# A two-layer retention block with a feed-forward network: the first projection split around the second half of the output projection, and GpSimd's bias add placed behind the gate

## The chip, the core and the metric

The kernel runs on one core of one Trainium2 chip. A core has TensorE (PE, matrix products, written to PSUM; the load of a stationary operand, PEld, is listed apart), VectorE (DVE), ScalarE (ACT), GpSimd (POOL) and SyncE (SP, which here only starts transfers). The engines run their own instruction lists and wait for each other by semaphores. The metric is device time in microseconds (us), the median of several runs. The kernel before: 781.55 us, median of 3 runs (780.99 to 783.78).

## The reference, cut to what matters

The input x has 8 sequences of 1024 tokens and width 128. With plain layer norms inside and around:

```
def forward(x):                        # twice (LAYERS = 2)
    p = layer_norm(x, g1, b1) @ proj_w + proj_b
    q, k, v, xo = split(p, 4)          # 16 heads of 8
    scores = (q @ k.T) * D             # D: decay gamma^(n-m), causal
    ret = (scores @ v) * silu(xo)
    x = x + ret @ reto_w + reto_b
    h = layer_norm(x, g2, b2)
    x = x + gelu(h @ ffn1_w + ffn1_b) @ ffn2_w + ffn2_b
    ...
x = x + layer_norm(forward(layernorm(x)))
y = layernorm(x) @ sign(weights).T * scale + bias
x = x + clip(y, -100, 100)
```

Everything is float32.

## The kernel before, in words

The 8 sequences are two streams of 4. The 1024 tokens are walked in 8 steps of 128, so one step of one stream is 4 tiles of 128 tokens by 128 columns, and the decay between steps is carried in `state`. A step has four phases: layer 0 of both streams, layer 1 of both streams. `play` is one turn: it does the retention part of the next phase `r` and the feed-forward part of the present phase `f`, interleaved by hand. There are 31 turns with both, and they are called here by the phase of `f` in the step, turn 0 to turn 3. In turns 1 and 3 the closing work of a stream is added (`fin` and `tail`: the last norms, the sign product, clip, add, store); 13 of the turns with both parts have a `tail`. Nothing plans the order at run time: each engine has its list, in the order in which `play` writes it.

What matters here is the end of a turn and the start of the next one.

On PE, the first projection has four outputs in the four banks R[0] to R[3] (query, key, value, gate input). To reach float32 precision each is the sum of three matmuls of 128x512: `high_passes` (L311, L312) multiply two halves of the weight by the rounded input `z1_h`, and `low_pass` (L315) multiplies the weight by the remainder `z1_l`. At the end of a turn PE runs `scores(3)` (L457), the first half of the output projection (`output_projection(0)`, L510 into F2), `retention(2)` (L486), `earlier_tiles(3)` (L472), the transposes of the next phase's normed input (`z1_transposes`, L319), `retention(3)` (L486), the second half of the output projection (L510 into R[3]), and all three passes of output 0 of the next phase's projection. The next turn begins with outputs 2, 1 and 3, in turns with a tail with `z4_transposes` ahead of output 3; then come the sums for the state (L424), the transposes of the second norm (`z2_transposes`, L319 into F2) and the feed-forward products.

On DVE the same stretch is: the gate (`gates`, L1003), `apply_gates(0)` (L1043), the mask of the last scores (`mask_whole(3)`, L1016), `add_retention(r, 0)` (L913, which waits for the output projection's first half and for GpSimd's bias add), statistics of that half, `apply_gates(1)` (L1043), `pair_shifted(r, 0)` (L787), `low_part` (L816, which makes `z1_l`); then, in the next turn, `add_retention` of the second half (L913), its statistics, and `second_normalise` (L781), which makes Z2 for `z2_transposes`. ScalarE rounds the transposed input into `z1_h` (`z1_high`, L585). GpSimd takes inverse roots (L1153), adds the bias of the output projection to the residual (`first_bias`, L1149 on X), prepares the next input (`input_copy`, L1149 on XRB) and does clip and last add of the output (L1205, L1208).

Of the kernel before, what the change touches and what calls it, by code (L numbers as in the profile page):

```python
# [8 lines left out]
P = 128  # L9
# [90 lines left out]
def retention_ffn(nc, x, columns, rows, consts, proj_w, reto_w, ffn1_w, ffn2_w, sign_w, out):  # L100
# [3 lines left out]
    with ExitStack() as ctx:  # L104
# [190 lines left out]
        def _(pe):  # L295
# [14 lines left out]
            def high_passes(dst, w_h, w_l, z_h):  # L310
                nc.tensor.matmul(dst, w_h, z_h, start=True, stop=False)  # L311
                nc.tensor.matmul(dst, w_l, z_h, start=False, stop=False)  # L312

            def low_pass(dst, w_h, z_l):
                return nc.tensor.matmul(dst, w_h, z_l, start=False, stop=True)  # L315
# [11 lines left out]
                    pe.wait_ge(gelu_ok, r.count(HC, -HC))  # L327
                transposes(F[1], Z1).then_inc(z1_t, 1)

            def project(r, n):  # L330

                if n == 0:
                    pe.wait_ge(z1_hok, r.count(1, 1))
                    if r.past():
                        pe.wait_ge(masked, r.count(MASKS, 0))
                        pe.wait_ge(copied, r.count(COPIES, 0))
                elif n == OUTS - 1 and r.past():
                    pe.wait_ge(res1, r.count(2, 0))

                w = slice(n * P, (n + 1) * P)  # L340
                high_passes(R[n], wp_h[:, r.layer, w], wp_l[:, r.layer, w], z1_h[:, :])
                if n == 0:
                    pe.wait_ge(z1_lok, r.count(1, 1))
                low_pass(R[n], wp_h[:, r.layer, w], z1_l[:, :]).then_inc(projected, 1)

            def z4_transposes(tail):

# [28 lines left out]
            def play(s, has_r, has_f, fin, lst, tail):  # L376
# [84 lines left out]
                def earlier_tiles(t):  # L461

                    if t == 0:
                        pe.wait_ge(vt_ok, r.count(1, 1))
                        if r.past(PHASES):
                            pe.wait_ge(state_ok, r.count(1, 1 - PHASES))
                    if t == PAIR and has_f:
                        pe.wait_ge(res2, f.count(2, 1))
                    dst = (RET, F[0])[t // PAIR]
                    opens = t % PAIR == 0  # L470
                    for g in range(QUAD):
                        nc.tensor.matmul(dst[quad(g), t * P:(t + 1) * P], state[quad(g), ly, st, t, :],  # L472
                                         qd[quad(g), t, :], start=opens, stop=False, skip_group_check=True)
# [29 lines left out]
                def output_projection(h):  # L503

                    pe.wait_ge(gated_ok, r.count(2, h + 1))
                    if h == 0 and has_f:
                        pe.wait_ge(res2, f.count(2, 2))
                    dst = (F2, R[OUTS - 1])[h]
                    for t in range(h * PAIR, (h + 1) * PAIR):
                        mm = nc.tensor.matmul(dst[:, t * P:(t + 1) * P], gated[:, t, :], wo[:, ly, :],  # L510
                                              start=True, stop=True, skip_group_check=True)
                    mm.then_inc(reto_done, 1)

                if has_r:
                    project(r, 2)
                    project(r, 1)
                if tail is not None:
                    z4_transposes(tail)
                if has_r:
                    project(r, 3)  # L520
                if has_r and has_f:
                    whole_sums()
                if has_f:
# [26 lines left out]
                if has_r:  # L550
                    scores(2)
                    earlier_tiles(0)
                    earlier_tiles(1)
                    earlier_tiles(2)
                    retention(0)
                    retention(1)
                    scores(3)
                    output_projection(0)
                    retention(2)
                    earlier_tiles(3)  # L560
                    if tail is not None:
                        pe.wait_ge(yb_ok, tail.group(1, 1))
                    if not r.final:
                        z1_transposes(r.after(1))
                    retention(3)
                    output_projection(1)
                    if not r.final:
                        project(r.after(1), 0)


            pe.wait_ge(first_params, FIRST_PARAMS_IN)
# [2 lines left out]
            mm.then_inc(prep_pe, 1)  # L574
            z1_transposes(Turn(0, 0))
            pe.wait_ge(prep, PREP_W)
            project(Turn(0, 0), 0)
            run(pe, play)
            ending()

# [174 lines left out]
        def _(dve):  # L755
# [58 lines left out]
            def low_part(r, dst, src, high, sem_h, sem_l):  # L814
                dve.wait_ge(sem_h, r.count(1, 1))
                nc.vector.tensor_tensor(dst[:, :], src[:, :], high[:, :].bitcast(F32), ALU.subtract).then_inc(sem_l, 1)  # L816
# [88 lines left out]
            def play(s, has_r, has_f, fin, lst, tail):  # L905
# [18 lines left out]
                def pair_shifted(n, h):  # L924
                    dve.wait_ge(ln2, n.count(6, 3 * h + 2))
                    pair = both(h)
                    shifted(vv2[:, pair], mv2[:, pair, :]).then_inc(ln2, 1)
# [171 lines left out]
                if has_r:  # L1099
                    gates()  # L1100
                    apply_gates(0)
                    mask_whole(3)
                    dve.wait_ge(xb1, r.count(1, 1))
                    add_retention(r, 0)
                    pair_sums(r, 0)
                    pair_moments(r, 0)
                    apply_gates(1)
                    pair_shifted(r, 0)
                    if not r.final:
                        dve.wait_ge(projected, r.count(OUTS, OUTS))  # L1110
                        low_part(r.after(1), z1_l, F[1], z1_h, z1_hok, z1_lok)

            first_norm(Turn(0, 0))

# [32 lines left out]
        def _(pool):  # L1147
# [42 lines left out]
            def play(s, has_r, has_f, fin, lst, tail):  # L1190
                r, f = s.after(1), s

                def residual_input():

                    pool.wait_ge(y3_ok, fin.group(1, 1))
                    add_row(YG, Y3, ROW_LG, ALU.mult).then_inc(yg_ok, 1)
                    pool.wait_ge(yg_ok, fin.group(1, 1))
                    pool.wait_ge(xrb_ok, fin.group(1, 1))
                    nc.gpsimd.tensor_tensor(U3[fin.stream][:, :, :], YG[:, :, :], XRB[fin.stream][:, :, :],
                                            ALU.add).then_inc(u3_ok, 1)  # L1200

                def output():
                    pool.wait_ge(yb_ok, tail.group(1, 1))
                    carry_wait()
                    nc.gpsimd.tensor_scalar(YC[:, :, :], YB[:, :, :], CLIP, -CLIP, ALU.min, ALU.max).then_inc(yc_ok, 1)  # L1205
                    pool.wait_ge(yc_ok, tail.group(1, 1))
                    pool.wait_ge(stored[tail.stream], tail.step(16, 16))
                    nc.gpsimd.tensor_tensor(OUT[tail.stream][:, :, :], YC[:, :, :], U3[tail.stream][:, :, :],  # L1208
                                            ALU.add).then_inc(out_ok, 1)

                if has_f:
                    for h in range(TILES // PAIR):
                        pair = slice(h * PAIR, (h + 1) * PAIR)
                        inverse_root(rs2[:, pair], vv2[:, pair], ln2, f.count(6, 3 * h + 3), rs2_ok)
                    pool.wait_ge(z2_ok, f.count(2, 2))
                    add_row(X[f.stream], X[f.stream], ROW_F2B + f.layer).then_inc(xb2, 1)
                if has_r and has_f:

                    pool.wait_ge(sum_out, f.count(1, 1))
                    nc.gpsimd.tensor_tensor(state[:, f.layer, f.stream, :, :], state_sum[:, :, :],  # L1220
                                            over_tiles(con[:, C_SM:C_SM + CHUNK]), ALU.mult).then_inc(state_ok, 1)
                if tail is not None and not has_r:
                    output()
                if fin is not None:
                    inverse_root(rs3[:, :], vv3[:, :], ln3, fin.group(4, 4), rs3_ok)
                if fin is not None and has_f:
                    residual_input()
                if has_f and not has_r:
                    inverse_root(rs4[:, :], vv4[:, :], ln4, fin.group(4, 4), rs4_ok)
                if lst is not None:  # L1230
                    inverse_root(rs4[:, :], vv4[:, :], ln4, lst.group(4, 4), rs4_ok)
                if has_r:
                    first_bias(r)
                if has_r and not r.final:
                    first_root(r.after(1))
                if fin is not None and not fin.last_time:
                    input_copy(fin.after(2))
                if tail is not None and has_r:
                    output()
# [75 lines left out]
```

## Time and profile before

| | |
|---|---|
| median of 3 runs | 781.55 us |
| the profiled execution's own time | 781.13 us |
| its span, first to last instruction | 779.3 us |
| PE busy | 718.9 us, 92% of the span |
| PEld busy | 611.2 us, 78% |
| DVE busy | 624.0 us, 80% |
| ACT busy | 502.7 us, 65% |
| POOL busy | 332.4 us, 43% |
| chain that ended last, by engine | PE 77%, DVE 15%, issue 4%, ACT 2% |

The profile is of one execution. "Busy" is the sum of an engine's instructions. The difference between the span and the execution's own time, 1.8 us, lies around the instructions. PE is busy nearly all the time, so what it still waits for is to be read from the waits, and the order within a turn from the timeline.

### The profile page before, as it was taken

To read this page: it belongs to the slowest core of one execution; us is meant where nothing else is said; L and a number is where in the kernel's file an instruction comes from. 1 tells how busy PE (TensorE), PEld (TensorE's weight loads), DVE (VectorE), ACT (ScalarE), POOL (GpSimd) and SP (SyncE) were. 2 spreads that over 40 slices of the span, in tenths; PEclk is the share of its full clock that TensorE was granted. 3 is DMA by queue.
4 is the path that set the end of the run, shared out by engine and by line. 5 is a ranking of instruction groups with operands and counts; after the bars stand their busy time and mean duration, and the time that the engine had idled before them with its cause. 6 is when DMAs were issued, how large, how long until landed. Compare 5 with 4: busy or idle time off the path is not lost.

```text
span 779.3 us, 31087 instructions
## 1 busy us (share of the span) xinstructions
PE 718.9 (92%) x12992; PEld 611.2 (78%) x12992; DVE 624.0 (80%) x2229; ACT 502.7 (65%) x947; POOL 332.4 (43%) x390
## 2 busy tenths in 40 slices
PE   4799999999999999999999999999999999999984
PEld 3688788878887788887888888887888778888763
DVE  4777778888888888888888888888887888888866
ACT  3576677667776577765766767665777657776630
POOL 5422225353362635434362542635345263634432
PEclk9799999999999999999999999999999999999996
DMA  5010000010010100101010010101001010010000
GB/s 165 2 30 2 3 3 3 3 29 3 3 30 2 29 3 3 30 2 30 2 30 3 3 28 3 31 3 30 3 2 30 3 29 3 3 30 2 16 15 27
DMA packets 19483, 13.06 MB, mean 17 GB/s; under 512 B 784, under 2 KB 18576, under 8 KB 19344
## 3 DMA queue, kind: packets, MB, share of 16 engines
q1 hardware_dynamic: 17616, 9.49, 4.2%
q8 instruction: 103, 1.69, 0.9%
q10 hardware_dynamic: 1728, 1.59, 0.6%
q14 instruction: 36, 0.29, 0.1%
HBM read 6.88 MB, written 4.19 MB: 14 GB/s over the span
## 4 chain that ended last, share of the span: by engine, by line
PE 77%; DVE 15%; issue 4%; ACT 2%; POOL 1%; DMA 1%; POOLq 0%; DVEq 0%; ACTq 0%
PE F L498 15%; PE R L457 12%; PE F L486 6%; PE F L319 6%; PE F L311 5%; PE R L315 4%; PE R L311 4%; PE R L312 4%; PE F L315 4%; PE F L312 4%; DVE gated L1043 3%; PE R L510 3%; DVE gate L1003 3%; PE F L510 3%; DVE Z L781 2%
## 5 line engine op out<-in xcount | busy, mean ns | idle before, releaser
L1153 POOL TENSOR_TENSOR rs<-vv,power 128x4 f32<-128x4 f32 (+1 forms) x144 | 130.1, 904 | 389.9 <-DVE vv L787 368.2
L1016 DVE TENSOR_TENSOR S<-R,con 128x256 f32<-128x256 f32 (+1 forms) x224 | 126.1, 569 | 50.7 <-PE R L457 44.8
L457 PEld LDWEIGHTS R<-qd,kx 32*128 32x128 f32 x4096 | 127.6, 188 | 33.1 <-DVE S L1016 14.2
L457 PE MATMUL R<-qd,kx 32*128 32x128 f32 (+3 forms) x4096 | 141.6, 275 | 5.0 <-DVE S L1016 3.9
L679 ACT ACTIVATE S<-R 128x384 f32<-128x384 f32 x192 | 91.6, 492 | 67.7 <-PE R L457 59.5
L498 PE MATMUL F<-w,hid 128*128 128x128 f32 x992 | 119.0, 278 | 0.0
L498 PEld LDWEIGHTS F<-w,hid 128*128 128x128 f32 x992 | 113.1, 192 | 1.2
L1149 POOL TENSOR_TENSOR X<-X,row 128x512 f32<-128x512 f32 x64 | 81.8, 1278 | 23.0 <-DVE Z L781 23.0
L585 ACT ACTIVATE z_h<-F 128x512 fp32r<-128x512 f32 x64 | 38.3, 599 | 82.2 <-PE F L319 82.2
L703 ACT ACTIVATE hid<-F,f1bias 128x512 f32<-128x512 f32 x128 | 84.4, 686 | 3.7 <-PE F L315 2.7
L690 ACT COPY vx<-vb 32x512 f32<-32x512 f32 x128 | 78.3, 612 | 1.1
L621 ACT ACTIVATE v_in<-R,pbias 128x512 f32<-128x512 f32 x32 | 22.1, 689 | 64.2 <-PE R L315 64.2
L319 PE MATMUL F<-con,Z 128*128 128x128 f32 x318 | 52.9, 289 | 10.4 <-DVE Z L781 8.4
L311 PE MATMUL F<-z_h,w_h 128*128 128x512 f32 x128 | 57.3, 448 | 1.3 <-ACT hid L703 1.0
L311 PE MATMUL R<-z_h,wp_h 128*128 128x512 f32 x128 | 55.1, 431 | 0.8 <-ACT z_h L585 0.8
L315 PE MATMUL R<-z_l,wp_h 128*128 128x512 f32 x128 | 51.3, 401 | 0.0
L312 PE MATMUL R<-z_h,wp_l 128*128 128x512 f32 x128 | 51.2, 400 | 0.0
L319 PEld LDWEIGHTS F<-con,Z 128*128 128x128 f32 x318 | 35.0, 143 | 20.6 <-issue 10.5
L312 PE MATMUL F<-z_h,w_l 128*128 128x512 f32 x128 | 50.5, 394 | 0.0
L989 DVE TENSOR_SCALAR kx<-kd,con 128x256 f32<-128x256 f32 x160 | 50.3, 382 | 0.0
L759 DVE BATCH_NORM_STATS2 st<-X 128x6 f32<-128x128 f32 x192 | 46.2, 282 | 3.8
L816 DVE TENSOR_TENSOR z_l<-F,z_h 128x512 fp32r<-128x512 f32 x64 | 44.0, 687 | 6.5 <-ACT z_h L585 6.5
(118 smaller groups left out, 1419.3 us busy)
## 6 DMA issues: line engine op xcount, KB each, us to landing
xin<-x_dram SPq DMA_DIRECT2D x16, 256.0 KB, 3.2
out_dram<-OUT SPq DMA_DIRECT2D x15, 256.0 KB, 2.4
w<-ffn_w_dram ACTq DMA_DIRECT2D x2, 512.0 KB, 7.8
wp<-proj_w_dram ACTq DMA_DIRECT2D x1, 512.0 KB, 5.5
row<-rows_dram SPq DMA_DIRECT2D x1, 512.0 KB, 10.0
con<-consts_dram SPq DMA_DIRECT2D x1, 370.0 KB, 5.5
out_dram<-OUT SPq DMA_DIRECT2D x2, 128.0 KB, 1.8
wo_in<-reto_w_dram SPq DMA_DIRECT2D x1, 128.0 KB, 6.6
```

The lines of the kernel that those rows point to most:

```text
L311: nc.tensor.matmul(dst, w_h, z_h, start=True, stop=False)
L312: nc.tensor.matmul(dst, w_l, z_h, start=False, stop=False)
L315: return nc.tensor.matmul(dst, w_h, z_l, start=False, stop=True)
L319: last = nc.tensor.transpose(dst[:, t * P:(t + 1) * P], src[:, t, :], ident)
L457: mm = nc.tensor.matmul(window(R[g][:, 0:S_TILE], c), kx[quad(g), t * CHUNKS + c, :, :], queries, start=True, stop=True, skip_group_check= ...
L498: mm = nc.tensor.matmul(dst[:, t * P:(t + 1) * P], hid[:, c, t, :], w2[:, fly, c, :], start=(c == 0), stop=(c == HC - 1), skip_group_check ...
L679: nc.scalar.activation(S[t][:, banks, S_DIAG:], RB[:, banks, S_DIAG:S_TILE], ACT.Copy).then_inc(copied, 1)
L690: ins = nc.scalar.copy(dst, src)
L703: nc.scalar.activation(hid[:, n, :, :], by_tile(F[n % 2][:, :]), ACT.Gelu, bias=f1bias[:, fly * HC + n:fly * HC + n + 1]).then_inc(gelu_ok, 1)
L1016: nc.vector.tensor_tensor(S[t][:, banks, 0:n], RB[:, banks, 0:n], causal, ALU.mult).then_inc(masked, 1)
L1149: return nc.gpsimd.tensor_tensor(dst[:, :, :], a[:, :, :], over_tiles(row[:, n, :]), op)
L1153: nc.gpsimd.tensor_tensor(dst, src, power[:, 0:dst.shape[1]], ALU.pow).then_inc(done, 1)
```

## The change

Four edits, all of order. On PE `project` is cut into `project_high` and `project_low`. The high passes of output 0 stand ahead of the second half of the output projection, between it and `retention(3)`; its low pass stands in the next turn, behind the high passes of output 2. The first half of the output projection stands behind `retention(2)` and `earlier_tiles(3)`. On DVE `low_part` stands ahead of `pair_shifted(r, 0)`. On GpSimd, in the turns with `fin`, `first_bias` stands behind `first_root` and waits for the gate.

```
-            def project(r, n):
+            def project_high(r, n):
 ...
                 high_passes(R[n], wp_h[:, r.layer, w], wp_l[:, r.layer, w], z1_h[:, :])
+
+            def project_low(r, n):
                 if n == 0:
                     pe.wait_ge(z1_lok, r.count(1, 1))
-                low_pass(R[n], wp_h[:, r.layer, w], z1_l[:, :]).then_inc(projected, 1)
+                low_pass(R[n], wp_h[:, r.layer, n * P:(n + 1) * P], z1_l[:, :]).then_inc(projected, 1)
 ...
                 if has_r:
-                    project(r, 2)
-                    project(r, 1)
+                    project_high(r, 2)
+                    project_low(r, 0)
+                    project_low(r, 2)
+                    project_high(r, 1)
+                    project_low(r, 1)
                 if tail is not None:
                     z4_transposes(tail)
                 if has_r:
-                    project(r, 3)
+                    project_high(r, 3)
+                    project_low(r, 3)
 ...
                     scores(3)
-                    output_projection(0)
                     retention(2)
                     earlier_tiles(3)
+                    output_projection(0)
                     if tail is not None:
                         pe.wait_ge(yb_ok, tail.group(1, 1))
                     if not r.final:
                         z1_transposes(r.after(1))
                     retention(3)
+                    if not r.final:
+                        project_high(r.after(1), 0)
                     output_projection(1)
-                    if not r.final:
-                        project(r.after(1), 0)
 ...
                     apply_gates(1)
-                    pair_shifted(r, 0)
                     if not r.final:
                         dve.wait_ge(projected, r.count(OUTS, OUTS))
                         low_part(r.after(1), z1_l, F[1], z1_h, z1_hok, z1_lok)
+                    pair_shifted(r, 0)
 ...
-                if has_r:
+                if has_r and fin is None:
                     first_bias(r)
                 if has_r and not r.final:
                     first_root(r.after(1))
+                if has_r and fin is not None:
+                    pool.wait_ge(gate_ok, r.count(1, 1))
+                    first_bias(r)
```

PE behind the last block of scores, any turn with both parts (R scores, F and RET the retention, `gated` and `wo` the output projection, Z the normed input), before:

```order
L457 MATMUL R<-qd,kx 128x32 x4
L510 MATMUL F<-wo,gated 128x128 x2
L486 MATMUL F<-S,vx 32x128 x4
L486 MATMUL F<-S,vx 32x96 x4
L486 MATMUL F<-S,vx 32x64 x4
L486 MATMUL F<-S,vx 32x32 x4
L472 MATMUL F<-qd,state 32x128 x4
L319 MATMUL F<-con,Z 128x128 x4
```

PE at the same place, now:

```order
L459 MATMUL R<-qd,kx 128x32 x4
L488 MATMUL F<-S,vx 32x128 x4
L488 MATMUL F<-S,vx 32x96 x4
L488 MATMUL F<-S,vx 32x64 x4
L488 MATMUL F<-S,vx 32x32 x4
L474 MATMUL F<-qd,state 32x128 x4
L512 MATMUL F<-wo,gated 128x128 x2
L319 MATMUL F<-con,Z 128x128 x4
```

The first half of the output projection (L510, now L512) has moved behind one `retention` and one `earlier_tiles`.

PE from the end of the last `retention` into the next turn (z_h, z_l the input's rounded part and remainder, wp_h, wp_l the weight's), before:

```order
L486 MATMUL F<-S,vx 32x32 x4
L510 MATMUL R<-wo,gated 128x128 x2
L311 MATMUL R<-z_h,wp_h 128x512
L312 MATMUL R<-z_h,wp_l 128x512
L315 MATMUL R<-z_l,wp_h 128x512
L311 MATMUL R<-z_h,wp_h 128x512
L312 MATMUL R<-z_h,wp_l 128x512
L315 MATMUL R<-z_l,wp_h 128x512
```

PE at the same place, now:

```order
L488 MATMUL F<-S,vx 32x32 x4
L311 MATMUL R<-z_h,wp_h 128x512
L312 MATMUL R<-z_h,wp_l 128x512
L512 MATMUL R<-wo,gated 128x128 x2
L311 MATMUL R<-z_h,wp_h 128x512
L312 MATMUL R<-z_h,wp_l 128x512
L315 MATMUL R<-z_l,wp_h 128x512 x2
```

Two passes of 128x512 have moved ahead of the output projection's second half, and the low pass of output 0 behind the high passes of output 2. The number of matmuls is the same.

GpSimd in a turn with a tail (a turn 1; y and u the closing norms, X the residual, rs and nm roots and shifts, XRB the next input, the semaphores in brackets), before:

```order
L1149 TENSOR_TENSOR YG<-Y,row 128x512 [waits y3_ok]
L1199 TENSOR_TENSOR U<-YG,XRB 128x512 [waits xrb_ok,yg_ok]
L1149 TENSOR_TENSOR X<-X,row 128x512 [waits z1_ok]
L1153 TENSOR_TENSOR rs<-vv,power 128x4 [waits ln1,z1_ok]
L1170 TENSOR_TENSOR nm<-minus,rs 128x4 [waits rs1_ok]
L1149 TENSOR_TENSOR XRB<-xin,row 128x512 [waits u3_ok,x_in1]
```

GpSimd at the same place, now:

```order
L1155 TENSOR_TENSOR YG<-Y,row 128x512 [waits y3_ok]
L1205 TENSOR_TENSOR U<-YG,XRB 128x512 [waits xrb_ok,yg_ok]
L1159 TENSOR_TENSOR rs<-vv,power 128x4 [waits ln1,z1_ok]
L1176 TENSOR_TENSOR nm<-minus,rs 128x4 [waits rs1_ok]
L1155 TENSOR_TENSOR X<-X,row 128x512 [waits z1_ok,gate_ok]
L1155 TENSOR_TENSOR XRB<-xin,row 128x512 [waits u3_ok,x_in1]
```

The add on X has moved behind the root and the shift, and it, with all that follows on GpSimd, now waits for DVE's gate.

## Rows read from the trace of the kernel before

**Rows 1.** The list of waits: engine, line, releaser: us in total, times, longest.
```profile
PE R L510 <- DVE gated L1043: 17.7, 32, 0.6
DVE gated L1043 <- PE F L486: 16.2, 31, 0.6
...
PE F L510 <- DVE gated L1043: 11.8, 16, 1.4
```

**Rows 2.** Timeline of PE (start, length, line, operands, [idle before]), turn 1 into turn 2.
```profile
447.94 0.71 PE L510 MATMUL F<-wo,gated 128*128 128x128 f32 x4 [1.36 <-DVE gated L1043]
448.58 0.76 PE L486 MATMUL F<-S,vx 128*32 128x128 f32 x32
...
449.62 0.66 PE L319 MATMUL F<-con,Z 128*128 128x128 f32 x4
...
451.52 0.71 PE L510 MATMUL R<-wo,gated 128*128 128x128 f32 x4 [0.55 <-DVE gated L1043]
451.99 0.48 PE L311 MATMUL R<-z_h,wp_h 128*128 128x512 f32 x1
452.31 0.39 PE L312 MATMUL R<-z_h,wp_l 128*128 128x512 f32 x1
452.54 0.39 PE L315 MATMUL R<-z_l,wp_h 128*128 128x512 f32 x1
```

**Rows 3.** Timeline, all engines, the same turn 1: GpSimd against DVE.
```profile
442.85 1.27 POOL L1149 TENSOR_TENSOR X<-X,row 128x512 f32<-128x512 f32 x1
442.91 1.22 DVE L790 TENSOR_SCALAR minus<-mv 128x4 f32<-128x4 f32 x1
...
445.60 1.27 POOL L1149 TENSOR_TENSOR XRB<-xin,row 128x512 f32<-128x512 f32 x1
...
445.75 1.67 DVE L1003 SCALAR_TENSOR_TENSOR gate<-th,xo_in 128x512 f32<-128x512 f32 x1 [0.29 <-ACT th L644]
```

**Rows 4.** Timeline, all engines, the same stretch of a turn 3.
```profile
399.81 0.70 DVE L1003 SCALAR_TENSOR_TENSOR gate<-th,xo_in 128x512 f32<-128x512 f32 x1
...
401.24 1.49 DVE L1016 TENSOR_TENSOR S<-R,con 128x1280 f32<-128x1280 f32 x1 [0.26 <-PE R L457]
...
401.61 1.28 POOL L1149 TENSOR_TENSOR XRB<-xin,row 128x512 f32<-128x512 f32 x1
...
403.71 1.27 POOL L1208 TENSOR_TENSOR OUT<-YC,U 128x512 f32<-128x512 f32 x1
...
404.55 0.45 DVE L787 TENSOR_SCALAR vv<-mv 128x2 f32<-128x2 f32 x1
```

**Rows 5.** Timeline, all engines, end of turn 1 and start of turn 2.
```profile
450.31 0.60 ACT L585 ACTIVATE z_h<-F 128x512 fp32r<-128x512 f32 x1 [2.98 <-PE F L319]
...
451.39 0.16 DVE L787 TENSOR_SCALAR vv<-mv 128x2 f32<-128x2 f32 x1
...
452.27 0.42 DVE L913 TENSOR_TENSOR X<-R,X 128x256 f32<-128x256 f32 x1
...
454.55 0.60 DVE L781 TENSOR_SCALAR Z<-X,mv,rs 128x128 f32<-128x128 f32 x2 [0.33 <-POOL rs L1153]
454.63 0.40 PE L315 MATMUL R<-z_l,wp_h 128*128 128x512 f32 x1
...
454.96 0.46 PE L424 MATMUL F<-vt,kt 128*32 128x32 f32 x32
...
455.35 0.66 PE L319 MATMUL F<-con,Z 128*128 128x128 f32 x4
...
456.67 0.69 DVE L816 TENSOR_TENSOR z_l<-F,z_h 128x512 fp32r<-128x512 f32 x1
...
457.73 0.63 PE L315 MATMUL F<-z_l,w_h 128*128 128x512 f32 x2
```

**Rows 6.** Timeline, all engines, start of a turn 1, with the tail's transposes.
```profile
429.96 0.60 DVE L781 TENSOR_SCALAR Z<-X,mv,rs 128x128 f32<-128x128 f32 x2 [0.33 <-POOL rs L1153]
...
431.19 0.66 PE L319 MATMUL F<-con,Z 128*128 128x128 f32 x4
```

More of the change, by code:

```diff
@@ L576, in _ @@
             pe.wait_ge(prep, PREP_W)
-            project(Turn(0, 0), 0)
+            project_high(Turn(0, 0), 0)
             run(pe, play)
```

## The prediction

> **What bounds the kernel now.** I read the page first: PE is busy for 92% of the span and the chain that ended last runs for 77% through PE, so the end is set by PE's own list and by what PE still waits for. The list of waits comes next. In it PE has two waits that come back, both for DVE's `gated` and both at the output projection [rows 1]: 17.7 us ahead of its second half, in 32 turns, and 11.8 us ahead of its first half, in 16. Together that is 29.5 us, 3.8% of the time, and it is the most that the change can take out. The timeline then shows what stands around each. The second half starts 0.55 us behind the end of `retention(3)`, since DVE must see that end, multiply by the gate and signal back [rows 2]. The first half waits 1.36 us in a turn 1 [rows 2]; there the same timeline shows DVE held up twice by GpSimd: a 128x4 scaling of 1.22 us that starts 0.06 us into GpSimd's bias add, and a gate of 1.67 us that starts 0.15 us into GpSimd's XRB [rows 3]. In a turn 3 the gate has 0.70 us [rows 4].
>
> **First half of the output projection, later.** It goes behind `retention(2)` and `earlier_tiles(3)`, which have 449.62 - 448.58 = 1.04 us of PE work that does not need the gate [rows 2]. A wait of up to 1.04 us is covered by that alone. The wait of 1.36 us shrinks to 0.3 by it, and the GpSimd edit takes the rest: with the bias add out of the way the scaling no longer runs into it (up to 0.9 us; the span of 1.22 us ends with the add), and with XRB queued behind the gate the gate has 0.70 instead of 1.67 us. So the 11.8 us go: **-11.8**. What is late next is `add_retention(r, 0)`, which follows the first half and starts some 0.25 us later (1.04 us less the waits and the time that DVE's long mask took anyway, in turn 3 until 402.73 [rows 4]); behind it stand that half's statistics and then `apply_gates(1)`. DVE sits idle ahead of that for PE, 16.2 us in 31 turns [rows 1], 0.5 us each, so I cost it at nothing; if the cover fails it is 0.1 to 0.2 us a turn, and it falls into the time in which PE now has two passes to do.
>
> **High passes of output 0, earlier.** They need `z1_h`. In turn 1 it is done at 450.31 + 0.60 = 450.91, and `retention(3)` is done at 451.52 - 0.55 = 450.97 [rows 2, 5], so they start at once, with little to spare. Their cost start to start is 452.54 - 451.99 = 0.55 us, exactly the wait; but the change from these passes to a plain float32 product costs more than a step between passes, 454.96 - 454.63 = 0.33 against 452.54 - 452.31 = 0.23 [rows 2, 5]. The second half would then start about 0.10 us later than now. Behind it two passes are gone, 2 x 0.23 = 0.46. PE is ahead by 0.46 - 0.10 = 0.36 us a turn. The bounds: with no delay and the whole wait used, 0.55; with the delay and nothing given back later, -0.10.
>
> **What is late next.** The chain from the second half to `z2_transposes` does not move with PE: the projection's second half, then `add_retention` 0.75 us behind its start (451.52 to 452.27 [rows 2, 5]), statistics, an inverse root on GpSimd, and the last Z2 tiles, ready at 454.55 + 0.60 = 455.15. All this comes 0.10 us later with the second half, so 455.25. PE takes the first two tiles at 455.35 and the last two about 0.2 us on (my estimate, half of the four), 455.57 [rows 5]. With 0.06 us allowed for the signal, the last two can come at most 0.26 us earlier. Next comes the low pass of the feed-forward product at 457.73, behind a z_l that ends at 456.67 + 0.69 = 457.36 on a DVE that has no gap since Z2; with the same 0.10 and 0.06 that is 457.52, so 0.21 [rows 5]. I take 0.2 in a turn that starts without the tail's transposes. Where these lie ahead of `z2_transposes` there is room: Z2 is ready at 430.56 and PE arrives at 431.19, 0.63 us later [rows 6], and the full 0.36 stays.
>
> There are 31 turns in which a next projection follows. 13 of the turns that follow have a tail: 13 x 0.36 = 4.7. The other 18: 18 x 0.2 = 3.6. Together **-8.3**, of the 17.7 that stand in the list.
>
> **The low pass of output 0, and DVE's order.** The low pass now stands behind two more passes and the second half, so its input has about 1 us more; `low_part` comes sooner too, since it no longer queues behind `pair_shifted` (0.16 us, 0.45 where GpSimd's output add holds it [rows 4, 5]). `pair_shifted` itself comes 0.7 us later; the root of it is needed only with the second half's statistics, more than 1 us on. Both at nothing. Query, key and value outputs end in the same order as before.
>
> **GpSimd behind the gate.** The bias add must be done before `add_retention(r, 0)`. In turn 3 the gate ends at 400.51, the add of 1.27 us would end near 401.9, and DVE is at its long mask until 402.73 [rows 3, 4], so 0.8 us are spare: nothing. Behind the add stand XRB, the clip and the output's add, which take 403.71 + 1.27 - 401.61 = 3.37 us [rows 4]. They would end near 405.25, 0.3 later than now, just when `pair_shifted` comes up on DVE in its new place. On how long DVE can be held there the Trainium skill (SBUF — State Buffer, "Who interferes with whom") speaks against the change: the port pair of DVE and GpSimd is an exclusive lock for the whole instruction, and whoever comes second waits it out. The trace has 0.29 us of such a hold at this place (0.45 less 0.16). By the page's rule it could be the whole 1.27 us of the output add, in 13 turns, and the sum would be 773.6. The row's hold hits nothing that DVE needs at once, since `add_retention` waits for the second half anyway, so I take 0.
>
> **Sum.** 781.13 (the profiled execution) - 11.8 - 8.3 = 761.0. The median of the runs is 0.4 above the profiled time, so the forecast is 761 us.
>
> **Rivals.**
> More stays than I think. If the second half is not delayed and no chain behind it binds, each turn keeps 0.46 us: 31 x 0.46 = 14.3, and 781.1 - 11.8 - 14.3 = 755.0; with the full 0.55 it is 752. For it: the 0.10 is one read of one step. Against it: Z2 has only 0.4 us of room [rows 5].
> The Z2 chain takes it all. The high passes go into the gap, but PE then waits at `z2_transposes` for what it gained: 781.1 - 11.8 = 769.3, and with the second half 0.10 late in each turn 772.4. For it: every number of the chain is within a few tenths. Against it: the 0.63 us of the turns with a tail.
> The output's add holds `pair_shifted` in full: it ends near 405.25, when `pair_shifted` comes, and 1.27 us of hold less some 0.3 that DVE has to spare [rows 4] in 13 turns is 12.6 us: 773.6. For it: the two meet within 0.1 us. Against it: to be held in full DVE must come just behind the add's start, not at its end.
> The change does not do what it says: the first half waited for DVE, and PE now waits those 11.8 us at `retention(3)`, for the long mask that DVE does behind the gate, while the Z2 chain takes back the high passes: 781.1, no change. Against it: in turn 3 the mask starts after a wait for PE [rows 4].
> **Slower.** In the 13 turns with a tail everything on GpSimd from the bias add on hangs on the gate. If its end comes d later than 405.25, `pair_shifted` holds DVE, `add_retention` of the second half stands behind it, and the turn that follows, which has no room, is late by d - 0.3. It eats the whole gain from 13 x (d - 0.3) = 20.1, so from d = 1.85; at d = 2.5 the time is 761 + 28.6 = 789.6. Against it: the same four operations have 0.3 us of hold today.
>
> **How the numbers follow.** The forecast, 757 to 766: 0.58. More stays, 752 to 757: 0.15. The chain takes it, 766 to 772: 0.15. The output's add holds DVE, 772 to 777: 0.04. No change, within 0.5% (about what a measurement of this kernel can tell from none): 0.04. Slower: 0.04. So faster 0.92, same 0.04, slower 0.04. The range 753 to 772 leaves out the last three cases (0.12) and the lower edge of the second (0.03), under 2 in 10.
>
> **What would show it.** Right: the wait of PE for `gated` at the first half is gone and no gate is above 0.8 us; ahead of the second half PE has two passes and a gap under 0.1 us; `z2_transposes` shows a new wait for Z of 0.1 to 0.2 us in turns without a tail and none in the others; turn 1 is as long as turn 3. Wrong: a wait at `retention(3)` for the long mask or at the high passes for `z_h`, a `pair_shifted` of over 0.5 us, or a wait for Z above 0.3 us in turns with a tail.

## The result, and the profile after

| | before | after |
|---|---|---|
| median, us | 781.48 (780.99 to 783.78, 4 runs) | 753.18 (752.49 to 754.62, 4 runs) |
| ratio, 95% interval | | 0.9634 (0.9618 to 0.965) |
| profiled execution, its span | 781.13, 779.3 | 752.49, 750.7 |

The kernel is 28.3 us faster; 20.1 us were forecast. By the two profiled executions it is 28.6 against 20.1, so 8.5 us are to be explained beside what was foreseen.

The page of after, part 1 and the shares by engine of part 4:

```profile
PE 719.2 (96%) x12992; PEld 606.3 (81%) x12992; DVE 607.8 (81%) x2229; ACT 501.0 (67%) x947; POOL 328.1 (44%) x390
...
PE 93%; DVE 3%; issue 1%; DMA 1%; ACT 0%; POOL 0%; POOLq 0%; DVEq 0%; ACTq 0%
```

PE's busy time is as before, 719.2 against 718.9 us, with as many matmuls; what went is idle time. The chain that ended last ran 77% through PE and 15% through DVE; now it is 93% and 3%. The list of waits of after answers to [rows 1]:

```profile
POOL X L1155 <- DVE gate L1009: 12.8, 12, 1.4
...
PEld R L512 <- DVE gated L1049: 10.3, 32, 1.1
...
PEld F L315 <- DVE z_l L822: 4.3, 19, 0.2
```

Neither of PE's two waits for `gated` is left at the top. The weight load (PEld) of the second half still waits for `gated`, but beside the two passes that PE now runs. The wait of 12.8 us is the new one of the bias add for the gate. The last line is new and small: the weight load of the feed-forward low pass waits for `z_l`.

The timeline of after, all engines, from a turn 1 into a turn 2, answers to [rows 2, 5]:

```profile
433.55 0.76 PE L488 MATMUL F<-S,vx 128*32 128x128 f32 x32
...
434.25 1.28 POOL L1214 TENSOR_TENSOR OUT<-YC,U 128x512 f32<-128x512 f32 x1
...
434.31 0.50 PE L311 MATMUL R<-z_h,wp_h 128*128 128x512 f32 x1
...
434.65 0.40 PE L312 MATMUL R<-z_h,wp_l 128*128 128x512 f32 x1
434.75 0.68 DVE L822 TENSOR_TENSOR z_l<-F,z_h 128x512 fp32r<-128x512 f32 x1
...
434.89 0.71 PE L512 MATMUL R<-wo,gated 128*128 128x128 f32 x4
...
435.35 0.20 DVE L793 TENSOR_SCALAR vv<-mv 128x2 f32<-128x2 f32 x1
...
435.64 0.42 DVE L919 TENSOR_TENSOR X<-R,X 128x256 f32<-128x256 f32 x1
...
438.24 0.78 PE L319 MATMUL F<-con,Z 128*128 128x128 f32 x4
...
438.85 0.60 PE L319 MATMUL RET<-con,v_in 128*128 128x128 f32 x4
```

`retention(3)` is followed at once by two passes (434.31, 434.65) and these by the second half (434.89), without a gap. In before `retention(3)` stood here:

```profile
450.21 0.76 PE L486 MATMUL F<-S,vx 128*32 128x128 f32 x32
```

From the start of `retention(3)` to that of the second half it was 451.52 - 450.21 = 1.31 us [rows 2] and is 434.89 - 433.55 = 1.34 us. `pair_shifted` (DVE, 435.35, 0.20) now stands behind `low_part` (434.75), and GpSimd's output add (434.25 to 435.53) is nearly done when it comes.

The gate and the bias add in that turn 1, from the timelines of DVE and of GpSimd, answer to [rows 3]:

```profile
430.14 0.69 DVE L1009 SCALAR_TENSOR_TENSOR gate<-th,xo_in 128x512 f32<-128x512 f32 x1
```

```profile
430.91 1.29 POOL L1155 TENSOR_TENSOR X<-X,row 128x512 f32<-128x512 f32 x1 [1.39 <-DVE gate L1009]
```

The gate has 0.69 us instead of 1.67, and the add starts 0.08 us behind it.

To see where the time went I measured turns, from the start of one second half (L510 or L512 into R) to that of the next. From PE's timeline of before, and then of after, the two starts around one turn 3:

```profile
381.52 0.71 PE L510 MATMUL R<-wo,gated 128*128 128x128 f32 x4 [0.55 <-DVE gated L1043]
...
404.69 0.71 PE L510 MATMUL R<-wo,gated 128*128 128x128 f32 x4 [0.55 <-DVE gated L1043]
```

```profile
368.30 0.71 PE L512 MATMUL R<-wo,gated 128*128 128x128 f32 x4
...
390.90 0.71 PE L512 MATMUL R<-wo,gated 128*128 128x128 f32 x4
```

That is 404.69 - 381.52 = 23.17 us before and 390.90 - 368.30 = 22.60 after. The same was done for all turns, with the first five left out (they have no tail yet). 48 of the 52 turns lie within some 0.05 us of this table; the others are 22.30 (a turn 0) and 21.42 (the last, a turn 2) before, and 21.66 and 21.50 (turn 2s) after:

| us | turn 0 | turn 1 | turn 2 | turn 3 | four turns |
|---|---|---|---|---|---|
| before | 22.23 | 24.61 | 22.01 | 23.17 | 92.02 |
| after | 21.43 | 22.58 | 21.44 | 22.59 | 88.04 |
| gain | 0.80 | 2.03 | 0.57 | 0.58 | 3.98 |
| gain as forecast | 0.46 | 1.72 | 0.20 | 0.36 | 2.74 |

The forecast's row has 0.36 in turns 1 and 3 and 0.2 in turns 0 and 2 for the high passes, and the listed waits of 1.36 and 0.26 us at the first half in turns 1 and 0. What is missing is 1.24 us in four turns, between 0.2 and 0.4 in each. So no single turn was misjudged, and the experiments had to look for something that all turns have.

### The profile page after: what moved, and what is told of

The parts are those of the page before. It is cut to its first block, busy times and chain, and to the rows that moved or that the text cites. A ratio compares the mean times of both kernels' runs of the same rounds, so it can differ in the third digit from the quotient of the medians.

```text
span 750.7 us, 31101 instructions
## 1 busy us (share of the span) xinstructions
PE 719.2 (96%) x12992; PEld 606.3 (81%) x12992; DVE 607.8 (81%) x2229; ACT 501.0 (67%) x947; POOL 328.1 (44%) x390
## 4 chain that ended last, share of the span: by engine, by line
PE 93%; DVE 3%; issue 1%; DMA 1%; ACT 0%; POOL 0%; POOLq 0%; DVEq 0%; ACTq 0%
PE R L459 18%; PE F L500 16%; PE F L488 6%; PE F L319 5%; PE RET L488 5%; PE F L311 5%; PE R L311 5%; PE F L315 4%; PE F L312 4%; PE R L315 4%; PE R L312 4%; PE F L512 3%; PE RET L474 2%; PE F L474 2%; PE R L512 2%; PE RET L319 2%
## 5 line engine op out<-in xcount | busy, mean ns | idle before, releaser
L1159 POOL TENSOR_TENSOR rs<-vv,power 128x4 f32<-128x4 f32 (+1 forms) x144 | 127.5, 885 | 352.7 <-DVE vv L793 331.0
L319 PE MATMUL F<-con,Z 128*128 128x128 f32 x318 | 53.1, 287 | 10.3 <-DVE Z L787 8.4
L311 PE MATMUL R<-z_h,wp_h 128*128 128x512 f32 x128 | 58.2, 455 | 0.8 <-ACT z_h L591 0.8
L319 PEld LDWEIGHTS F<-con,Z 128*128 128x128 f32 x318 | 36.3, 143 | 16.7 <-DVE Z L787 4.8
L488 PE MATMUL F<-S,vx 128*32 128x128 f32 (+3 forms) x2048 | 49.4, 236 | 0.1
L488 PEld LDWEIGHTS F<-S,vx 128*32 128x32 f32 x2048 | 42.0, 109 | 6.9 <-issue 5.4
```

The costliest lines, as they stand in the source:

```text
L319: last = nc.tensor.transpose(dst[:, t * P:(t + 1) * P], src[:, t, :], ident)
L488: mm = nc.tensor.matmul(dst[quad(g), t * P + c * CHUNK:(t + 1) * P].rearrange("p (b n) -> p b n", n=CHUNK), vx[:, t, c, g, :], window(S[t] ...
L1159: nc.gpsimd.tensor_tensor(dst, src, power[:, 0:dst.shape[1]], ALU.pow).then_inc(done, 1)
```

## The experiments

Two theories stood at the start. S: the missing time is the cost of passing between products that use the whole 128x128 array and products with 32-wide tiles; the first half, a full product, stood alone among 32-wide ones and now stands beside the full transposes (`z1_transposes`, L319), which saves such passages in every turn. W: it is a wait somewhere that the forecast left out or priced too low. Each edit below is against the kernel it names. Brackets behind a time hold its lowest and highest run, brackets behind a ratio to before its 95% interval. The kernel before was measured again beside them: 781.96 us beside the first four, 783.12 beside the last four. Turns are listed from turn 0 to turn 3, each by the usual length of its kind.

**The first half alone** (against before).

```
                     scores(3)
-                    output_projection(0)
                     retention(2)
                     earlier_tiles(3)
+                    output_projection(0)
```

> The kernel before with one edit of the change: the first half of the output projection behind retention(2) and earlier_tiles(3). Theory S (tile shapes: TensorE pays some 0.08 us each time its list goes between products with a full 128x128 stationary tile and products with 32-wide tiles, and beside the transposes the first half saves two such passages, 0.16 us a turn): turn 1 gains 0.87 (its first half's wait, up to the point where retention(3) waits for the long mask), turn 0 gains 0.26 + 0.16, turn 2 gains 0.16 + 0.16, turn 3 gains 0.16, 12.8 us in all: 768.7. Theory W (only the waits for the gate go, and the extra gain of the change comes from the high passes): no passage saved, 9.3 us: 772.2. By S turn 3, which had no wait at the first half, is 0.16 us shorter; by W it stays at 23.17.

Measured: 771.53 us, 0.9864 (0.9851 to 0.9877). Turns: 21.88, 23.88, 21.71, 23.06. The total fell between the two, nearer W, and for that reason says little; the turns say more. Turn 3, which had no wait at the first half, gained 0.11 us, and that is S. Turn 1 gained only 0.73 instead of 1.36: the list of waits of this kernel has the wait at the second half grown, and two small ones, at the first half and at the retention behind it.

```profile
PE R L510 <- DVE gated L1043: 19.9, 32, 1.0
...
PE F L510 <- DVE gated L1043: 2.3, 7, 0.3
...
PE F L486 <- DVE S L1016: 1.7, 7, 0.2
```

So in a turn 1 the move by itself covers about half of the wait; the rest stays at the first half (0.3 us), at the mask (0.2) and at the second half, which waits 0.68 us in a turn 1 and 0.55 before. The 1.0 us of the list is that of the last second half of the run.

**The high passes alone, with DVE's order** (after, with the first half and GpSimd's add back).

```
                     scores(3)
+                    output_projection(0)
                     retention(2)
                     earlier_tiles(3)
-                    output_projection(0)
 ...
-                if has_r and fin is None:
+                if has_r:
                     first_bias(r)
 ...
-                if has_r and fin is not None:
-                    pool.wait_ge(gate_ok, r.count(1, 1))
-                    first_bias(r)
```

> The change without the move of the first half and without GpSimd's edit: high passes ahead of the second half, low pass later, low_part ahead of pair_shifted. S: 0.44 us in the 13 turns whose next one has a tail, 0.25 in the other 18, where PE then waits 0.1 to 0.2 us for Z2 and for the second norm's remainder: 10.2 us, 771.3. W: the whole wait of 0.55 us stays gained in 31 turns, 17 us: 764.5.

Measured: 774.75 us (769.18 to 777.3), 0.9891 (0.9859 to 0.9924). Turns 21.90, 24.17, 21.72, 22.70, so 0.33, 0.44, 0.29 and 0.47 less than before. The turns are the finding: the high passes give 0.46 us, not 0.36, in turns 1 and 3, and 0.3, not 0.2, in the others. DVE's order is in this kernel too, and its share was not taken apart. The total is above both expectations because three of the seven turn 1s of the profiled execution took 25.6 us instead of 24.17. Why is seen in the windows over one of these turns (PEclk, the granted clock, is the column behind the five engines; it is followed by the DMA share and GB/s):

```profile
168.00:171.00 3.00, 1.62 (x53) 1.47 (x43) 2.68 (x4) 1.99 (x5) 2.84 (x6) 1.00 0.04 11
171.00:172.50 1.50, 1.50 (x39) 1.28 (x40) 1.47 (x3) 0.00 (x0) 1.06 (x1) 0.57 0.97 293
172.50:174.00 1.50, 1.50 (x16) 0.87 (x12) 0.53 (x5) 0.00 (x0) 0.00 (x0) 0.50 0.16 46
174.00:175.50 1.50, 1.50 (x35) 1.16 (x34) 0.33 (x1) 0.60 (x1) 0.00 (x0) 0.79 0.00 0
```

Ahead of it PE waited 1.38 us for `gated`; then the granted clock fell from 1.00 to 0.50, from 2.4 to 1.2 GHz, and PE, busy all through, needed 1.4 us more for the turn. The DMA burst in the second row isn't what sets these turns apart: three of the four turn 1s without a fall have it too, with DMA shares of 1.03 to 1.13 in windows of 0.6 and 0.8 us. Of the six executions two took 769.2 and 769.5 us, at a mean granted clock of 0.984, and four 774.7 to 777.3 us, at 0.973 to 0.975. After has no such wait and no such turn.

**GpSimd's bias add alone** (against before).

```
-                if has_r:
+                if has_r and fin is None:
                     first_bias(r)
                 if has_r and not r.final:
                     first_root(r.after(1))
+                if has_r and fin is not None:
+                    pool.wait_ge(gate_ok, r.count(1, 1))
+                    first_bias(r)
```

> The kernel before with GpSimd's edit alone: bias add behind the gate in the turns with fin. Both theories: turn 1 loses its 1.36 us of wait and is as long as turn 3, 7 x 1.36 = 9.5: 772; the gate there takes 0.70 us. Rival G (the gate of turn 1 is late for another reason, such as the tanh on ScalarE): no change, 781.5.

Measured: 775.63 us (774.17 to 775.81), 0.9911 (0.9897 to 0.9924), some 3.5 us worse than expected. Turns 22.45, 23.16, 22.25, 23.20. Turn 1 did what was expected, 1.45 us less, and is now like turn 3; but turns 0 and 2, which follow a turn with a tail, are 0.23 us longer than before. The timeline, all engines, at the end of a tail turn:

```profile
401.10 1.27 POOL L1208 TENSOR_TENSOR OUT<-YC,U 128x512 f32<-128x512 f32 x1
...
401.73 0.67 DVE L787 TENSOR_SCALAR vv<-mv 128x2 f32<-128x2 f32 x1
```

GpSimd's output add, now later, runs from 401.10 to 402.37, and `pair_shifted`, 0.16 us in [rows 5], lasts until 402.40, when the add ends. Behind it wait `low_part` and `add_retention`, the head of the chain to the next turn's Z2.

**The first half between `retention(2)` and `earlier_tiles(3)`** (against after).

```
                     scores(3)
                     retention(2)
-                    earlier_tiles(3)
                     output_projection(0)
+                    earlier_tiles(3)
```

> The changed kernel with the first half of the output projection one place earlier: behind retention(2), ahead of earlier_tiles(3). No wait for the gate comes back (retention(2) covers 0.70 us), but a full 128x128 product then stands between two products with 32-wide tiles. S: 0.16 us a turn comes back, 31 x 0.16 = 5: 758. W: no wait changes, so 753.2.

Measured: 756.52 us (755.7 to 757.7), 0.9669 (0.9655 to 0.9682). The turns are 21.56, 22.70, 21.56, 22.71: each 0.12 us longer, whether it ever had a wait or not. In this kernel the first half has 32-wide work on both sides. PE's timeline of this kernel, and then of after:

```profile
390.18 0.71 PE L512 MATMUL F<-wo,gated 128*128 128x128 f32 x4
390.82 0.42 PE L474 MATMUL F<-qd,state 32*32 32x128 f32 x8
391.18 0.66 PE L319 MATMUL F<-con,Z 128*128 128x128 f32 x4
391.77 0.76 PE L488 MATMUL F<-S,vx 128*32 128x128 f32 x32
```

```profile
384.84 0.40 PE L474 MATMUL F<-qd,state 32*32 32x128 f32 x8
385.17 1.32 PE L488 MATMUL RET<-S,vx 128*32 128x128 f32 x64
...
388.14 0.42 PE L474 MATMUL F<-qd,state 32*32 32x128 f32 x8
388.49 0.71 PE L512 MATMUL F<-wo,gated 128*128 128x128 f32 x4
389.04 0.60 PE L319 MATMUL F<-con,Z 128*128 128x128 f32 x4
389.56 0.76 PE L488 MATMUL F<-S,vx 128*32 128x128 f32 x32
```

From start to start the first half takes 390.82 - 390.18 = 0.64 us ahead of a 32-wide product and 389.04 - 388.49 = 0.55 ahead of the full transposes; the transposes take 391.77 - 391.18 = 0.59 behind a 32-wide product and 389.56 - 389.04 = 0.52 behind the full one. That is 0.16 us for the same matmuls, of which 0.12 arrives in the turn. S holds, W does not: PE's list of waits has no new row and none above after's. Why a passage costs this time isn't shown.

**`earlier_tiles(3)` joined with `earlier_tiles(2)`** (against after): one change of shape fewer. What goes is a stretch of 32x32 tiles between 128x32 tiles and the full product. A passage from 32-wide tiles to the full array stays, so this goes beyond S as it is worded above.

```
                     earlier_tiles(2)
+                    earlier_tiles(3)
 ...
                     scores(3)
                     retention(2)
-                    earlier_tiles(3)
                     output_projection(0)
```

> The changed kernel with earlier_tiles(3) beside earlier_tiles(2), so that its 32x32 tiles no longer stand between retention(2) and the first half; the same instructions otherwise. Theory S (passages between tile shapes cost TensorE time): one change of shape less, some 0.1 us in 31 turns, 3 us: 750. Theory W (only waits count): no wait is there to take, 753.2, or more if retention(3) now waits for the long mask, which ends 0.1 us ahead of it in turn 0.

Measured: **749.82 us** (748.43 to 750.92), 0.9581 (0.9559 to 0.9602), the fastest of all and below the interval of after. The turns are 21.32, 22.47, 21.31, 22.47, each 0.11 or 0.12 us shorter. PE's timeline of this kernel:

```profile
383.75 0.61 PE L474 MATMUL F<-qd,state 32*32 32x128 f32 x16
384.30 1.32 PE L488 MATMUL RET<-S,vx 128*32 128x128 f32 x64
...
386.77 0.76 PE L488 MATMUL F<-S,vx 128*32 128x128 f32 x32
387.46 0.71 PE L512 MATMUL F<-wo,gated 128*128 128x128 f32 x4
```

The 8 matmuls on `state`, a step of 388.49 - 388.14 = 0.35 us in after, are gone from ahead of L512. Joined with 8 others of the same shape they add 0.22 us there: 384.30 - 383.75 = 0.55 for 16, against 385.17 - 384.84 = 0.33 for 8 in after. The rest of 0.13 us is what standing alone cost them, and 0.12 of it arrives in the turn.

**DVE's order back** (against after). H: `pair_shifted` is held by the output add as in the kernel with the bias add alone, and costs 0.2 to 0.4 us in turns 0 and 2.

```
                     apply_gates(1)
+                    pair_shifted(r, 0)
                     if not r.final:
                         low_part(r.after(1), z1_l, F[1], z1_h, z1_hok, z1_lok)
-                    pair_shifted(r, 0)
```

> The changed kernel with DVE's order undone: pair_shifted(r, 0) ahead of low_part again. Theory H (the hold): behind a turn with a tail GpSimd's output add holds pair_shifted to its end, 0.3 to 0.5 us, low_part and add_retention of the second half queue behind it, and the next turn, which has no room, is late by that: 13 x 0.45 = 6, 759; turns 0 and 2 have 21.9 instead of 21.4, turns 1 and 3 are unchanged. Rival, as in the prediction: worth nothing, 753.2.

Measured: 759.29 us (758.74 to 760.01), 0.9704 (0.9685 to 0.9723). Turns 21.84, 22.59, 21.82, 22.59: 0.4 us more in turns 0 and 2, nothing in 1 and 3. The timeline, all engines, at the end of a tail turn:

```profile
436.51 1.28 POOL L1214 TENSOR_TENSOR OUT<-YC,U 128x512 f32<-128x512 f32 x1
...
437.02 0.80 DVE L793 TENSOR_SCALAR vv<-mv 128x2 f32<-128x2 f32 x1
...
437.15 0.71 PE L512 MATMUL R<-wo,gated 128*128 128x128 f32 x4
...
438.33 0.41 DVE L919 TENSOR_TENSOR X<-R,X 128x256 f32<-128x256 f32 x1
```

`pair_shifted` is held for 0.64 us beyond its 0.16. `add_retention` starts 438.33 - 437.15 = 1.18 us behind the second half; in after it is 435.64 - 434.89 = 0.75, as in before [rows 2, 5]. The difference, 0.43 us, is about what these turns lose. The list of waits also has the weight load of the low pass for `z_l`, 13 times, with up to 0.6 us. H holds.

**GpSimd's add back** (against after): the third experiment's edit undone.

```
-                if has_r and fin is None:
+                if has_r:
                     first_bias(r)
 ...
-                if has_r and fin is not None:
-                    pool.wait_ge(gate_ok, r.count(1, 1))
-                    first_bias(r)
```

> The changed kernel without GpSimd's edit. The late gate of turn 1 comes back: the 1.04 us of cover leave a wait of 0.4 us at the first half, and the long mask behind the late gate makes retention(3) wait some 0.3 more: turn 1 has 23.3 instead of 22.6, 7 x 0.7 = 5, 758; turns 0 and 2 unchanged. Rival (the cover alone is enough, as GpSimd's edit and the move take the same wait): 753.2 to 755.

Measured: 759.56 us (758.96 to 760.01), 0.9705 (0.9686 to 0.9725). Turn 1 is 23.41, 0.83 us more; the other three are within 0.02 of after. In this turn 1 PE waits 0.34 us at the first half and 0.25 at the mask, and the second half comes 0.17 us later behind its two passes. Beside the other edits, GpSimd's is worth what it does in turn 1, and nothing elsewhere.

**The first half back** (against after).

```
                     scores(3)
+                    output_projection(0)
                     retention(2)
                     earlier_tiles(3)
-                    output_projection(0)
```

> The changed kernel with the first half of the output projection back behind scores(3). S: the waits of turns 0 and 2 come back (0.26 and 0.16) and 0.12 us of passages in every turn: turns 0 to 3 at 21.9, 22.7, 21.75, 22.7, 760.8. W: only the waits, 0.26 in turn 0 and 0.16 in turn 2: 757.

Measured: 760.23 us (759.07 to 761.37), 0.9714 (0.9693 to 0.9736). Turns 21.90, 22.70, 21.72, 22.70: more by 0.47, 0.12, 0.28 and 0.11. In turns 1 and 3, where the gate is early, the whole cost is the passages; in turns 0 and 2 there are 0.35 and 0.16 us of wait beside them. Of these 0.51 us in four turns PE's row of the list has less: nine waits at the first half in the whole run, 2.3 us.

## Why the prediction was right and where it was wrong

The measured 753.2 us lies below the forecast's 757 to 766. Every sign that the prediction named for being right came: beside the readings above, the longest of the 32 gates is 0.71 us. None that it named for being wrong came: the longest `pair_shifted` beside GpSimd's output add is 0.22 us, and PE has no wait for the mask at `retention(3)`. The signs told of the mechanism, not of its size.

**What failed: "First half of the output projection, later", -11.8.** The mechanism was right. The wait is gone, the gate has 0.69 us, turn 1 is as long as turn 3 (22.58 and 22.59), and the mask is not waited for. The size was wrong, because the step took the move's worth from PE's row in the list of waits alone, on two counts. For the same reason the 29.5 us that the prediction calls the most that the change can take out are no bound.

First, moving the block was priced at nothing beyond the wait. It changes PE's neighbours, and the block runs 0.12 us cheaper beside the full transposes, in every turn (fourth and eighth experiment): 4 x 0.12 = 0.48 of the 1.24 us missing in four turns.

Second, PE's row understates the waits. PE's timeline of before, `scores(3)` to the first half, in a turn 1 and a turn 2:

```profile
445.48 1.09 PE L457 MATMUL R<-qd,kx 32*128 32x128 f32 x32
...
468.75 1.09 PE L457 MATMUL R<-qd,kx 32*128 32x128 f32 x32
469.94 0.71 PE L510 MATMUL F<-wo,gated 128*128 128x128 f32 x4
```

In a turn 3 that step is 1.02 us. In turn 2 it is 469.94 - 468.75 = 1.19, 0.17 more, with no idle time marked and no entry in PE's row. In turn 1 it is 447.94 - 445.48 = 2.46 [rows 2], so 1.44 lost where the mark says 1.36; in turn 0 it is 1.35, so 0.33 where it says 0.26. Together 0.32 us in four turns. The list does have these waits, in the row of the weight load, which the step did not take up; before:

```profile
PEld F L510 <- DVE gated L1043: 15.0, 23, 1.5
```

It counts 23 waits where PE's row has 16: the seven turn 2s are in it, with 0.20 us each.

**The term of the high passes, -8.3, was mis-sized.** "PE is ahead by 0.46 - 0.10 = 0.36 us a turn" has a 0.10 us of which the trace shows 0.03. The forecast read 0.33 us for the step ahead of L424 [rows 5] as the price of going from the passes to any plain float32 product. It is the price of going to one with 32-wide tiles. PE's timeline of after has both kinds behind the same pass, in the start of a turn 1:

```profile
414.26 0.40 PE L315 MATMUL R<-z_l,wp_h 128*128 128x512 f32 x1
414.50 0.60 PE L319 MATMUL F<-con,Z 128*128 128x128 f32 x4
...
415.40 0.39 PE L315 MATMUL R<-z_l,wp_h 128*128 128x512 f32 x1
415.72 0.46 PE L426 MATMUL F<-vt,kt 128*32 128x32 f32 x32
416.11 0.66 PE L319 MATMUL F<-con,Z 128*128 128x128 f32 x4
416.61 0.60 PE L319 MATMUL RET<-con,v_in 128*128 128x128 f32 x4
```

It is 0.24 us to the full transposes and 0.32 to L426. The second half is a full product, so it came 0.24 us behind the second pass and 0.03 late in all. Without the 0.10 the turns would keep 0.46 and, where the chain to Z2 binds, 0.3. The second experiment measured 0.44 and 0.47, and 0.33 and 0.29: some 4 x 0.10 = 0.40 us more in four turns than was forecast.

The three make 0.48 + 0.32 + 0.40 = 1.20 of the 1.24 us. Turn by turn they make 0.29, 0.30, 0.39 and 0.22, where 0.34, 0.31, 0.37 and 0.22 are missing. The rest isn't resolved.

**"What is late next" was right.** Z2 does bind in turns 0 and 2 and not in the others. The first step of `z2_transposes` is 438.85 - 438.24 = 0.61 us in turn 2 and 416.61 - 416.11 = 0.50 in turn 1, 0.11 us of new wait where 0.1 to 0.2 was foreseen; the weight load of the low pass behind it waits up to 0.2 us for `z_l`. That is why these turns keep 0.3 and not 0.46.

**"The low pass of output 0, and DVE's order. Both at nothing" failed as a step, though the sum does not show it.** It is a net nothing of two opposite effects. GpSimd's edit puts the output add where DVE does `pair_shifted`; in the old order that costs 0.4 us in turns 0 and 2, 6.1 us in all (759.29 against 753.18). The new order of DVE takes it away. The forecast saw that the two meet, asked only what happens to `pair_shifted` in its new place, and so missed that the old place was the dangerous one. "GpSimd behind the gate ... nothing" is right in after and wrong without DVE's edit (third experiment). "Shrinks to 0.3 by it" is right of the wait at the first half (0.34 us in the seventh experiment), but not of the turn: without GpSimd's edit turn 1 keeps 0.83 us, since the mask and the second half are late there too.

**The rivals.** The time is that of "More stays" (752 to 755), and its first half is nearly what happened: the second half is delayed by 0.03 us only. Its second half is not, since the chain does bind; the passages and the unlisted waits filled up what that took, and that its time came out is luck. "The Z2 chain takes it all", the held `pair_shifted` and "slower" are refuted for after: the turns are shorter than each of them has it, and `pair_shifted` is held by 0.05 us at most. (The 773.6 us that the prediction first gives for a hold of the whole 1.27 us in 13 turns already take off the 0.3 us to spare that only its rival names; without them the sum is 777.5.) "The change does not do what it says" is seen in small in the first experiment: 0.2 us of waiting for the mask in seven turns.

**The edits together.** Undoing one of them in after costs 7.1 (first half), 6.4 (GpSimd) and 6.1 us (DVE's order), by medians whose ratios have intervals apart from that of after. By the ratios themselves, since the kernel before was slower beside these runs, it is 6.3, 5.5 and 5.5 us. The high passes were not undone by themselves.

## What to carry to other kernels

Price a moved block by start-to-start steps with the neighbours that it will have, not by the wait at its old place: PE's rows in the list of waits leave out short gaps, which the rows of its weight loads can show, and the neighbours' shapes change what the same matmuls take. Where one edit moves work on GpSimd, look at which instruction of DVE it will now run beside, and at what queues behind that one. A wait that repeats within 0.1 us in every turn is best found by turn lengths per kind of turn, in which even 0.1 us is plain while totals of two theories overlap.

## What the runs showed of the hardware

Passing between products on the whole array and products of 32-wide tiles costs PE time beyond the products: 0.09 us from L512 to L474 (0.64 against 0.55), 0.07 at the transposes behind it (0.59 against 0.52), 0.08 to 0.10 from a pass of 128x512 to L426 (0.32 against 0.24, or the 0.33 of [rows 5]). Keeping equal shapes together, by the fifth experiment, made the best kernel.

A `pair_shifted` of 128x2 that takes 0.16 us alone ended within 0.03 us of the GpSimd add of 128x512 that it ran into, in all 26 tail turns of the third and the sixth experiment (402.40 and 402.37; 437.82 and 437.79), and took 0.56 to 0.83 us. The Trainium skill (SBUF — State Buffer, "Who interferes with whom") says of DVE instructions in a 2-port mode, which a tensor_scalar such as this one can enter, that whoever issues first has the shared ports for the whole instruction and the other blocks. The trace agrees with that; in which mode the instruction ran, it doesn't show. In after the add has 0.18 us left when `pair_shifted` starts, and this one takes 0.20.

In the second experiment the granted clock fell from 1.00 to 0.50 some 0.6 to 1.0 us behind the end of a wait of PE of 1.36 to 1.38 us, three times of seven. In the profiled execution of before, with waits of 1.36 us at the same place, every turn 1 had 24.6 us. What decides between the two isn't settled.
